# K's part of the dispatch block as a loop on the engines, with one ring of eight PSUM banks

### What does this kernel compute?

```python
def reference(x, ctx_1024, ...):
    x = x + _L0_xattn_ref(ctx_1024, _layernorm(x), ...)          # a selective scan
    x = x + _L0_ffn_ref(_layernorm(x), ...)                      # 64 experts, 8 of them a token
    x = x + _L1_xattn_ref(_layernorm(x), ctx_1024, Wq, Wk, Wv, Wo, gq, gk)
    x = x + _L1_ffn_ref(_layernorm(x), w1, w2)                   # quantized feed-forward
    return x

def _L0_ffn_ref(...):            # the part whose rows are dispatched
    ...
    tok = order // TOP_K
    xs = x[tok]                  # rows sorted by expert
    gu = lax.ragged_dot(xs, jnp.swapaxes(gate_up_proj, 1, 2), group_sizes)
    ...

def _L1_xattn_ref(hidden_states, encoder_hidden_states, Wq, Wk, Wv, Wo, gq, gk):
    k = (encoder_hidden_states @ Wk).reshape(B, Skv, H, D)       # 4 x 512 x 16 x 128
    ...
    k = rmsnorm(k, gk)
    scores = jnp.einsum('bqhd,bkhd->bhqk', q, k) * scale
    ...
```

### What does the change do?

The 64 steps become a loop that every engine runs by itself: four passes over `hg` (a group of four heads), in each of them 16 unrolled steps (batch and position tile). The weights' columns and the address in `k_dram` depend on the loop's register, and so do the values of the waits. The groups of four and their order within a pass stay; the last group of a pass is transposed and kept before the next pass begins. The product and the transposes of a step share one PSUM bank out of eight, where there were six and two, and a product waits until the step eight before it has been kept. The buffer of squares has four tiles where it had two. Starting increments on the semaphores take the place of the first steps' missing waits. The indirect DMAs are as they were.

```diff
-        KB, TB = 6, 2
+        KB = 8
+        G4, NG4 = ST, BATCH
...
-        sq = p.sb("kv_sq", [P, 2, DM])
+        sq = p.sb("kv_sq", [P, G4, DM])
...
-        ps_t = [p.ps(f"ps_kt{i}", [P, DM]) for i in range(TB)]
...
+        def steps(hg, g):
+
+            return [(hg * NT + g * G4 + t, g * G4 + t) for t in range(G4)]
+
+        def rolled(eng, first, second):
+
+            with eng.Fori(0, ST) as hg:
+                for g in range(NG4 + 1):
+                    if g < NG4:
+                        for s, n in steps(hg, g):
+                            first(hg, s, n)
+                    if g >= 1:
+                        for s, n in steps(hg, g - 1):
+                            second(hg, s, n)
...
-            for s in range(KVS):
-                b, t, hg = kv_step(s)
-                sp.wait_ge(k_kept, s + 1)
-                sp.dma_start(m.k_dram[b, t, hg, :, :], k_out[:, s % ST, :]).then_inc(k_stored[s % ST], 16)
...
+            with sp.Fori(0, ST) as hg:
+                for n in range(NT):
+                    sp.wait_ge(k_kept, hg * NT + n + 1 + KB)
+                    sp.dma_start(m.k_dram[n // ST, n % ST, ds1(hg), :, :].rearrange("a p l -> (a p) l"),
+                                 k_out[:, n % G4, :]).then_inc(k_stored[n % G4], 16)
...
-            def turn(s):
+            pe.sem_inc(k_turned, G4)
+
+            def product(hg, s, n):
+                pe.wait_ge(k_kept, s + 1)
+                b, t, i = n // ST, n % ST, 0
+                for k in range(KC):
+                    for x, w in ((0, 0), (0, 1), (1, 0)):
+                        mm = pe.matmul(ps_k[n % KB][:, :], m.ctx_t[:, b, x, k, t * P:(t + 1) * P],
+                                       m.w_kv[w][:, k, bass.ds(hg * DM, DM)], start=i == 0, stop=i == 3 * KC - 1)
+                        i += 1
+                mm.then_inc(k_made, 1)
+
+            def turn(hg, s, n):
                 pe.wait_ge(k_normed, s + 1)
-                wait(pe, k_kept, s - TB + 1)
                 for h in range(ST):
-                    tr = pe.transpose(ps_t[s % TB][:, h * P:(h + 1) * P], k_n[:, s % ST, h * P:(h + 1) * P],
+                    tr = pe.transpose(ps_k[n % KB][:, h * P:(h + 1) * P], k_n[:, n % G4, h * P:(h + 1) * P],
                                       c.ident[:, :])
                 tr.then_inc(k_turned, 1)
 
             pe.wait_ge(raw_low, KC)
-            for s in range(KVS + ST):
-                if s < KVS:
-                    wait(pe, k_normed, s - KB + 1)
-                    kv_product(pe, ps_k[s % KB][:, :], m, s).then_inc(k_made, 1)
-                if s % ST == ST - 1:
-                    for s0 in range(max(s + 1 - 2 * ST, 0), s + 1 - ST):
-                        turn(s0)
+            rolled(pe, product, turn)
...
+            def square(hg, s, n):
+                act.wait_ge(k_made, s + 1)
+                act.wait_ge(summed, s + 1)
+                act.activation(sq[:, n % G4, :], ps_k[n % KB][:, :], ACT.Square).then_inc(k_squared, 1)
+
+            def keep(hg, s, n):
+                act.wait_ge(k_turned, s + 1 + G4)
+                act.wait_ge(k_stored[n % G4], (hg * NG4 + n // G4) * 16 + 16)
+                act.activation(k_out[:, n % G4, :], ps_k[n % KB][:, :], ACT.Copy, scale=gain[:, 0:1]).then_inc(k_kept, 1)
...
+            rolled(act, square, keep)
...
-            for t in range(KVS // ST):
...
+            with dve.Fori(0, ST) as hg:
+                for g in range(NG4):
+                    for s, n in steps(hg, g):
+                        dve.wait_ge(k_squared, s + 1)
+                        dve.tensor_reduce(ssum[:, g % 2, n % G4 * ST:(n % G4 + 1) * ST], by_head(sq[:, n % G4, :]),
+                                          AX.X, ALU.add).then_inc(summed, 1)
+                    dve.wait_ge(summed, hg * NT + (g + 1) * G4 + G4)
+                    root(hg, g)
+                    for s, n in steps(hg, g):
+                        dve.wait_ge(k_turned, s + 1)
+                        dve.tensor_tensor(out=by_head(k_n[:, n % G4, :]), in0=by_head(ps_k[n % KB][:, :]),
+                                          in1=rs[:, g % 2, n % G4 * ST:(n % G4 + 1) * ST]
+                                          .rearrange("p (h n) -> p h n", n=1).broadcast_to([P, ST, HD]),
+                                          op=ALU.mult).then_inc(k_normed, 1)
```

More of the change, by code:

```diff
@@ L876, in dispatch @@
         N = NH * HD
-        KB, TB = 6, 2
+        KB = 8
+        G4, NG4 = ST, BATCH
         raw = [p.sb(f"kv_raw{i}", [P, N]) for i in range(2)]
         g_q, g_k, gain = p.sb("g_q", [P, 1]), p.sb("g_k", [P, 1]), p.sb("gain", [P, 1])
-        sq = p.sb("kv_sq", [P, 2, DM])
+        sq = p.sb("kv_sq", [P, G4, DM])
         ssum, rs = p.sb("kv_ssum", [P, 2, NH]), p.sb("kv_rs", [P, 2, NH])
-        k_n = p.sb("kv_kn", [P, ST, DM])
-        k_out = p.sb("kv_k", [P, ST, DM])
+        half, slope = p.sb("kv_half", [P, NH], I32), p.sb("kv_slope", [P, NH])
+        k_n = p.sb("kv_kn", [P, G4, DM])
+        k_out = p.sb("kv_k", [P, G4, DM])
         ps_k = [p.ps(f"ps_kk{i}", [P, DM]) for i in range(KB)]
-        ps_t = [p.ps(f"ps_kt{i}", [P, DM]) for i in range(TB)]
         sent = p.sem("sent")
@@ L891, in dispatch @@
         k_turned, k_kept = p.sem("kv_k_turned"), p.sem("kv_k_kept")
-        k_stored = [p.sem(f"kv_k_stored{i}") for i in range(ST)]
-        half, slope = p.sb("kv_half", [P, NH], I32), p.sb("kv_slope", [P, NH])
+        k_stored = [p.sem(f"kv_k_stored{i}") for i in range(G4)]
+        ROOT_STEPS = 12
+        def steps(hg, g):
[9 more added lines that the diff above has]
+                            second(hg, s, n)
         @block.sync
@@ L901, in _ @@
                 sp.dma_start(g_k[:, :], d["g_k"].rearrange("(p a) -> p a", a=1)).then_inc(gains, 16)
-            for s in range(KVS):
-                b, t, hg = kv_step(s)
-                sp.wait_ge(k_kept, s + 1)
-                sp.dma_start(m.k_dram[b, t, hg, :, :], k_out[:, s % ST, :]).then_inc(k_stored[s % ST], 16)
-            for i in range(ST):
-                sp.wait_ge(k_stored[i], 16 * KVS // ST)
+            for i in range(G4):
+                sp.sem_inc(k_stored[i], 16)
+            with sp.Fori(0, ST) as hg:
[3 more added lines that the diff above has]
+                                 k_out[:, n % G4, :]).then_inc(k_stored[n % G4], 16)
+            for i in range(G4):
+                sp.wait_ge(k_stored[i], 16 * KVS // G4 + 16)
         @block.gpsimd
@@ L927, in _ @@
             pe.wait_ge(raw_low, KC)
-            for s in range(KVS + ST):
-                if s < KVS:
-                    wait(pe, k_normed, s - KB + 1)
-                    kv_product(pe, ps_k[s % KB][:, :], m, s).then_inc(k_made, 1)
-                if s % ST == ST - 1:
-                    for s0 in range(max(s + 1 - 2 * ST, 0), s + 1 - ST):
-                        turn(s0)
+            rolled(pe, product, turn)
         @block.scalar
         def _(act):
[L938 to L942, removed]
+            act.sem_inc(k_kept, KB)
+            def square(hg, s, n):
[6 more added lines that the diff above has]
+                act.activation(k_out[:, n % G4, :], ps_k[n % KB][:, :], ACT.Copy, scale=gain[:, 0:1]).then_inc(k_kept, 1)
             for j in range(KC):
@@ L947, in _, with root, link @@
             act.wait_ge(gain_made, 1)
[L948 to L955, removed]
+            rolled(act, square, keep)
         @block.vector
         def _(dve):
+            dve.sem_inc(summed, G4)
             def by_head(x):
                 return x.rearrange("p (h n) -> p h n", h=ST)
[L962 to L971, removed]
+            def root(hg, g):
+                x, y = ssum[:, g % 2, :], rs[:, g % 2, :]
+                done = [0]
+                def link(ins):
+                    done[0] += 1
+                    ins.then_inc(rooted, 1)
+                    dve.wait_ge(rooted, (hg * NG4 + g) * ROOT_STEPS + done[0])
                 link(dve.tensor_scalar(out=x, in0=x, scalar1=HD * EPS, scalar2=None, op0=ALU.add))
@@ L982, in root @@
                                                   op1=ALU.mult))
[L984 to L989, removed]
+                assert done[0] == ROOT_STEPS
             for j in range(KC):
```

### What does the profiler show before the change?

One profiled execution on the slowest core, in us unless ns is written; L12 is line 12 of the kernel. 1 busy time (PEld: TensorE's weight loads), 2 busy tenths in 40 slices (PEclk: granted clock), 3 DMA queues, 4 the chain that ended last, 5 costly groups with the idle time before them and its releaser, 6 DMA issues. The chain is left out here.

```text
span 3265.8 us, 44380 instructions
## 1 busy us (share of the span) xinstructions
PE 2480.5 (76%) x11158; PEld 1742.0 (53%) x11176; DVE 1987.2 (61%) x3120; ACT 1233.8 (38%) x2201; POOL 1615.0 (49%) x1277
## 2 busy tenths in 40 slices
PE   7725665557886799999999600299999999999576
PEld 3211221226675566776767500178888888887233
DVE  3679999997786344444444366455555555555685
ACT  3524344433354111111111210155555555555264
POOL 2356556543076666656556388244444444444122
PEclk9869899997998899999999855599999999999799
DMA  2017565642588777777776566543434333332101
GB/s 87 2 46 253 193 234 207 233 179 88 192 305 302 254 248 244 245 229 241 238 230 230 190 234 192 198 159 100 129 128 128 126 119 102 127 105 65 52 0 52
DMA packets 255430, 545.97 MB, mean 167 GB/s; under 512 B 23664, under 2 KB 89200, under 8 KB 252800
## 3 DMA queue, kind: packets, MB, share of 16 engines
q1 hardware_dynamic: 211328, 377.34, 33.6%
q0 software_dynamic: 44032, 167.80, 15.4%
HBM read 328.01 MB, written 217.06 MB: 167 GB/s over the span
## 5 line engine op out<-in xcount | busy, mean ns | idle before, releaser
L523 PE MATMUL ps_y<-c_state,ident 128*128 128x512 f32 x512 | 272.6, 660 | 201.3 <-DVE c_state L475 201.1
L448 POOL TENSOR_TENSOR b_u<-du,bc 128x1024 f32<-128x1024 f32 x128 | 301.1, 2353 | 212.1 <-DVE c_state L475 176.5
L1775 POOL TENSOR_SCALAR prob<-prob,rden 128x512 f32<-128x512 f32 x256 | 174.5, 694 | 294.4 <-DVE rden L1836 294.4
L467 DVE TENSOR_TENSOR_SCAN state<-ps_decay,b_u 128x1024 f32<-128x1024 f32 x128 | 293.1, 2290 | 16.5 <-issue 9.1
L1209 PE MATMUL ps_o<-w_dn,hid_t 96*128 x632 | 300.0, 597 | 0.0
L523 PEld LDWEIGHTS ps_y<-c_state,ident 128*128 128x128 f32 x512 | 93.0, 201 | 380.4 <-DVE c_state L475 310.5
L1703 ACT ACTIVATE prob<-ps_s,neg,q_rs 128x512 f32<-128x512 f32 x256 | 196.9, 774 | 246.7 <-DVE neg L1828 246.7
L1245 ACT ACTIVATE silu_g<-ps_gu 128x192 f32<-128x192 f32 x159 | 52.5, 330 | 606.7 <-PE ps_gu L1190 606.7
L1190 PE MATMUL ps_gu<-w_gu_high,rows_t_high 128*128 (+1 forms) x636 | 228.9, 360 | 32.9 <-issue 22.0
L419 ACT ACTIVATE ps_decay<-delta,a_neg 128x511 f32 x256 | 165.9, 681 | 223.0 <-DVE state L467 222.6
L1271 DVE TENSOR_TENSOR hid<-silu_g,ps_gu 128x192 f32<-128x192 f32 x159 | 56.2, 354 | 316.3 <-ACT silu_g L1245 316.3
(11 more groups left out here) (280 smaller groups left out, 6016.8 us busy)
## 6 DMA issues: line engine op xcount, KB each, us to landing
rows_dram<-zeros SPq DMA_DIRECT2D x15, 3584.0 KB, 14.3
raw_gu<-in_gate_up POOLq DMA_DIRECT2D x64, 768.0 KB, 4.9
rows<-rows_dram SPq DMA_DIRECT2D x160, 256.0 KB, 3.2
y_dram<-y SPq DMA_DIRECT2D x158, 256.0 KB, 2.7
bc<-bc_dram SPq DMA_DIRECT2D x64, 512.0 KB, 5.8
w_q<-wq_dram SPq DMA_DIRECT2D x64, 512.0 KB, 3.7
w_o<-wo_dram SPq DMA_DIRECT2D x16, 2048.0 KB, 8.1
w_dn<-in_down POOLq DMA_DIRECT2D x64, 384.0 KB, 4.4
```

The source lines that it names most:

```text
L448: pool.tensor_tensor(out=b_u[:, ec % 2, :, :], in0=m.du[:, ds1(b * EC + ec), :].broadcast_to([P, G, SEQ]), in1=bc[:, par, 0, :, :], op=ALU ...
L467: dve.tensor_tensor_scan(state[:, ec % 2, :], decay[ec % 2][:, :], b_u[:, ec % 2, :, :].rearrange("p g l -> p (g l)"), 0.0, ALU.mult, ALU. ...
L523: mm = pe.matmul(ps_y[ec][:, :], c.ident[:, :], c_state[:, ec % 2, g, :], start=False, stop=False)
L1775: pool.tensor_scalar(out=prob[:, qt, :], in0=prob[:, qt, :], scalar1=rden[:, qt:qt + 1], scalar2=1.0, op0=ALU.mult, op1=ALU.mult).then_inc ...
```

### What were the times without the change?

| | us |
|---|---|
| time, median of 3 runs | 3268.56 (3265.48 to 3269.34) |
| time of the profiled execution | 3267.34 |
| its span | 3265.8 |
| PE busy | 2480.5 |
| DVE busy | 1987.2 |
| ACT busy | 1233.8 |
| POOL busy | 1615.0 |
| L913, 128 indirect DMAs on POOL, first start to last start | 888.9 to 1058.3 |
| L942, 64 copies of K on ACT, first start to last start | 918.2 to 1037.5 |

### Did it help?

The kernel needs nearly the same time, 0.26% more.

The changed kernel takes 3277.03 us (median of 29 runs, 3267.95 to 3285.17), the kernel before 3268.53 (median of 30 runs, 3259.55 to 3280.97). The ratio is 1.0026, with a 95% interval from 1.0019 to 1.0034: slower by about 8.5 us. That is 10 us more than the forecast of 3267 and at the very end of its range, which ended at 3277; the clearer miss is the direction, since a slowdown of over 0.2% had been given 0.18.

A forecast was written before the change was run, and what follows sets the result against it. GpSimd's scatter, ending at 1059.27 us, was taken to bound the dispatch block. Boundaries of 12 to 18 us less about 2 left K ending before it, so about zero on the path: 3267 us, 3258 to 3277 in eight cases of ten.

The forecast's parts named there:

- the sum on the path is about zero: Dispatch block: K would end near 1048 to 1054 us, ahead of the scatter's 1059.27, so time stays at 3267 us.
- K stays off the path: Dispatch block: K, with about 21 us of slack, would end near 1048 to 1054 us, before GpSimd's scatter at 1059.27.
- the shared ring of banks: K's loop: own banks for the transposes remove TensorE's short waits, about 2 us in all; a group stays near 8 us.
- The slower rival: K's loop: register waits and moving addresses cost 1.5 us a group, K ends near 1075, time 3284 us; slower 0.18.
- The drain: Three inner boundaries of K's loop: VectorE idles an estimated 3 us at each; with jumps back 12 to 18 us.
- the jump back: K's loop, three inner boundaries: 1 to 3 us for each jump, within the 12 to 18 us.
- Register waits cost nothing: K's loop: waits on register values cost nearly nothing, as linked operations in the existing loop follow after 0.04 us.
- The faster rival: GpSimd's scatter: if its 5.46 us idle stretch comes from fetching unrolled code, up to 5 us gained; faster 0.16.
- The chances: Whole kernel: faster by over 0.2% 0.16, within 0.2% 0.66, slower by over 0.2% 0.18.

### Why was the prediction wrong about the time and right about the dispatch block?

**The main cause.** The kernel became 8.5 us slower (3277.03 against 3268.53, ratio 1.0026) because the experts' loop, which comes after the changed block and was not touched, stands elsewhere in TensorE's instruction stream. The step over its jump back (from the last transposes of one pass to the first product of the next) takes 0.85 us instead of 0.67, 79 times, 12.7 us in sum, and the experts block takes 804.4 us instead of 794.1. Shown in both directions: 27 idle instructions added on TensorE to the kernel before gave it the whole loss (0.87 us a jump, experts 803.8, kernel 3280.33, ratio 1.0042), and 37 added to the changed kernel took the loss away (0.66 us, experts 790.1, kernel 3264.57 against 3264.84 for the kernel before beside it, ratio 0.9999). The records of TensorE's sequencer show the extra time as one gap between two register instructions just behind the jump, 251 ns where it was 61.

**The step that failed** is "the sum on the path is about zero". The forecast summed what the changed block does and asked whether K stays ahead of the scatter. It took every later block as given, since none of its instructions changes. But the change takes 517 instructions, 480 of them matmuls, out of TensorE's stream (997 when a matmul counts as two), and all code behind them moves. The effect of that on the later blocks was put at nothing without a reason, and it was the one that decided the time: the experts block alone took 10.3 us longer where the two traces differ by 9.1 us in all; the other stretches add up to -1.2.

**K stays off the path: right, in part by luck.** The dispatch block has two halves: K (the keys, made by the engines whose steps became a loop) and GpSimd's scatter of 128 indirect DMAs, which was the longer by 21 us. The forecast had K end 10 to 16 us later, from a drain of 12 to 18 us at the three places where one pass of K's loop ends and the next begins, less 2 us that the shared ring of banks gives back. K ended 162.6 us after the first indirect DMA instead of 149.4, so 13.2 us later. The scatter ended 6.7 us behind it (1053.86 against 1047.18), and the dispatch block took 173.6 us instead of 174.7. But both terms were too small, and the two misses cancel. Counted from one group's chain of small operations to the next, the three groups across a boundary took 13.54, 14.14 and 14.55 us, where a group took 8.03 before: 18.1 us more. The other twelve took 90.7 us together instead of 96.1: 5.4 us less. The slower rival, K past the scatter because of dear register waits, did not happen.

**The drain: right in kind, its parts wrong.** I had put VectorE's idle time at a boundary at 3 us, and the jump back at 1 to 3 more; the second had no row behind it. Timeline after, the first boundary between passes:

```profile
932.65 3.44 PE L953 MATMUL ps_kk<-ident,kv_kn 128*128 128x128 f32 x16 [4.94 <-DVE kv_kn L1027]
...
935.84 10.47 PE L945 MATMUL ps_kk<-kv_w,kv_ctx 128*128 x45
...
938.14 0.69 DVE L1021 TENSOR_REDUCE kv_ssum<-kv_sq 128x4 f32<-128x512 f32 x1 [3.76 <-ACT kv_sq L967]
...
939.50 0.69 DVE L1021 TENSOR_REDUCE kv_ssum<-kv_sq 128x4 f32<-128x512 f32 x1 [0.68 <-ACT kv_sq L967]
```

The next pass's products (935.84) follow the last transposes (932.65 to 936.09 in the modelled ends) without a gap, so no jump shows there. With TensorE's part unrolled again, and so without its jump, the three boundaries took 13.72, 14.24 and 14.70 us, no less: TensorE's jump cost nothing here. VectorE waits 3.76 us for the first square, and then about 0.67 us more before each of the next three sums, since they come at the pace of fresh products: 5.8 us in all.

A part that the forecast did not have is the clock. TensorE has nothing to do for 4.94 us ahead of the last transposes, and its granted clock then falls to 0.54, near the lower of its two levels (1.2 GHz) (columns: length, busy time and instructions of PE, PEld, DVE, ACT and POOL, granted clock, DMA share, GB/s):

```profile
928.00:932.60 4.60, 0.00 (x0) 0.00 (x0) 4.15 (x17) 0.47 (x1) 3.38 (x5) 0.97 0.98 367
932.60:936.00 3.40, 3.35 (x17) 3.35 (x18) 1.78 (x3) 1.87 (x3) 2.58 (x3) 0.54 0.84 319
936.00:940.00 4.00, 4.00 (x19) 3.31 (x19) 1.18 (x2) 2.01 (x4) 3.00 (x4) 1.00 0.96 356
```

It was 0.50 at the other two boundaries, after 5.05 and 5.07 us idle. In the kernel before it was 1.00 from 930 to 1040 us. How much of a boundary's 6 us is due to it no run separates.

**Register waits cost nothing: right.** The linked operations of the square root start 0.21 us apart in the loop (907.14, 907.35, 907.56), as they did unrolled (1016.18, 1016.39, 1016.60). And the banks gave more than the 2 us that I allowed: before, TensorE waited 0.48 us in each group for the copies; now it doesn't, and a group in mid-flow takes 7.58 us (sums starting at 911.43 and 919.01) instead of 8.04. It is the banks and not the loop, since with TensorE unrolled again and the banks shared two groups took 7.47 and 7.59 us.

**The faster rival, that GpSimd's idle stretch near the scatter's end goes away and gives up to 5 us: mostly wrong.** The stretch of 5.46 us is 4.48 us after, at the same place in the scatter. It didn't go with the other engines' unrolled code. A part of it does go with TensorE's: over all eight traces it is 5.43 to 6.03 us in the three kernels in which TensorE's steps are unrolled, and 3.57 to 4.48 us in the five in which they are a loop, whatever the other engines have. That is the microsecond that the dispatch block gained; what the rest of the stretch is stays open.

**The chances** gave 0.18 to slower and 0.66 to no change. A clean argument about one block was taken for certainty about the kernel; with a thousand instructions moved ahead of three loops, more should have gone to both sides.

### What carries over to other kernels?

When a change adds or removes instructions ahead of a loop that runs often, compare the step over that loop's jump in both traces before explaining anything else: here 0.18 us a jump, times 79, made up the whole result, and it had nothing to do with what the change was for. The sequencer's own records tell more than the step: look for a gap just behind the branch that the other trace doesn't have. Test it by filling: a few dozen idle instructions on the engine, put where it waits anyway, in the kernel before as well as after; an effect that goes away with them came from the place of the code and not from the change itself. Idle instructions have a price (about 0.15 us each here), so they have to fit into slack: 229 of them gave the loop its cheap jump back and lost the gain again, as the dispatch block took 10.6 us longer. A tuned kernel can be on the lucky or the unlucky side without anyone having chosen it.

And when a sum comes out right, check its terms one by one: K's end was forecast well by two terms that were both too small.

### What did the runs show of the hardware?

The cost of TensorE's jump back takes two values in this loop of 127 instructions (matmuls counted twice): 0.66 to 0.67 us where it starts at 201, 9 or 110 modulo 256, and 0.84 to 0.87 at 228 and 233. That it repeats modulo 256 agrees with the remainders that were restored (201 twice at 2761 and once at 1993; 228 at 1764 and at 2788), but a period of 64 or 128 agrees with them as well. A period of 32 does not: 201 and 233 have the same remainder there, and one is cheap and the other dear.

In the dear kernels the sequencer stops once a pass for 190 to 222 ns longer than in the cheap ones, a few instructions behind the jump, in all but one of the 234 passes looked at, and four more gaps further on in the body are longer by 10 to 45 ns. In the cheap kernels none of the five is. The long one stands at 1771 of the count in two kernels and at 2794 in the third, 1023 further on. Why a loop that starts at 201 has no such gap, and what the engine does in it, stays open. The count is that of the built program; whether anything else stands ahead of it in the engine the profile doesn't show, so 256 is not necessarily a boundary at these numbers.

It isn't a transfer of code from memory. The instruction queues in the answer on DMA for the experts' stretch after (packets, MB, share) moved four packets in all, while the loop jumped some 79 times:

```profile
q8 instruction: 1, 0.02, 0.0%
q14 instruction: 3, 0.02, 0.0%
```

In the kernel before, with the cheap jump, they moved six in the same stretch.

The Trainium skill, Runtime: NRT & Kernel Launch, section Instruction fetch mechanics, says that instructions are fetched in blocks of 256 and that a taken branch whose target is outside the blocks held has to wait for a DMA. The four packets agree that no such fetch took place at each jump here, and yet the jump had two prices.

An increment of a semaphore takes TensorE about 0.14 to 0.15 us: 150 of them filled 22.6 us and 79 of them 11.2 us.
